# Storing the high and low parts of q and k once each, and assembling the four-group stacks by several loads

### What does this kernel compute?

```python
q = (x @ Wq + bq).reshape(B, S, N_HEAD, HEAD_DIM).transpose(0, 2, 1, 3)
k = (x @ Wk + bk).reshape(B, S, N_HEAD, HEAD_DIM).transpose(0, 2, 1, 3)
v = (x @ Wv + bv).reshape(B, S, N_HEAD, HEAD_DIM).transpose(0, 2, 1, 3)
scores = jnp.einsum('bhqd,bhkd->bhqk', q / math.sqrt(HEAD_DIM), k)
scores = scores + attention_bias              # the first attention alone
scores = jnp.where(src_mask, -jnp.inf, scores)  # the second: causal mask
probs = jax.nn.softmax(scores, axis=-1)
ctx = jnp.einsum('bhqk,bhkd->bhqd', probs, v)
```

### What was edited?

Each head's array in DRAM goes from 128 rows to 64, high above low. A projection tile is stored by two stores in place of four. The stacks in SBUF stay as they were: q by two loads of the 64 rows, giving (high, low, high, low), and k by three loads, 64, 32 and 32 rows, giving (high, low, low, high); the pairing of groups still gives the four products.

```diff
--- before.py
+++ after.py
@@ -69,6 +69,22 @@
     eng.nop(nofuse=True)
 
 
+def load_q_stack(sp, target, source, semaphore):
+
+    for at in (0, 2 * DH):
+        sp.dma_start(target[at:at + 2 * DH], source).then_inc(semaphore, DMA)
+
+
+def load_k_stack(sp, target, source, semaphore):
+
+    sp.dma_start(target[0:2 * DH], source).then_inc(semaphore, DMA)
+    sp.dma_start(target[2 * DH:3 * DH], source[DH:2 * DH]).then_inc(semaphore, DMA)
+    sp.dma_start(target[3 * DH:4 * DH], source[0:DH]).then_inc(semaphore, DMA)
+
+
+Q_LOADS, K_LOADS = 2, 3
+
+
 class Chain:
 
 
@@ -143,7 +159,7 @@
 
         self.rows = [dram(f"rows{n}", [B * S, D]) for n in range(2)]
 
-        self.qk = [{n: dram(f"{n}_stack_rows{layer}", [B * H, P, S]) for n in "qk"} for layer in range(2)]
+        self.qk = [{n: dram(f"{n}_stack_rows{layer}", [B * H, 2 * DH, S]) for n in "qk"} for layer in range(2)]
 
         self.v = [dram(f"v{layer}", [NBG, S, P]) for layer in range(2)]
 
@@ -504,11 +520,10 @@
             def _(sp):
                 def load_q(it, pair):
                     rows = qk["q"][bass.ds(it * HG, HG), :, 256 * pair:256 * (pair + 1)]
-                    sp.dma_start(q_pair[:, pair % 2, :, :].bitcast(F32), rows.rearrange("h p s -> p h s")
-                                 ).then_inc(q_in[pair % 2], DMA)
+                    load_q_stack(sp, q_pair[:, pair % 2, :, :].bitcast(F32), rows.rearrange("h d s -> d h s"), q_in[pair % 2])
 
                 def load_k(it, g, j):
-                    sp.dma_start(k_stack[:, g % 2, j, :].bitcast(F32), qk["k"][it * HG + j, :, :]).then_inc(k_in[j], DMA)
+                    load_k_stack(sp, k_stack[:, g % 2, j, :].bitcast(F32), qk["k"][it * HG + j, :, :], k_in[j])
 
                 def load_values(it, g):
                     sp.dma_start(values[:, g % 2, :, :], v_dram[it].rearrange("(k p) f -> p k f", p=P)
@@ -582,9 +597,9 @@
                     pair, j, half = place(u)
                     tile = 2 * pair + half
                     if u % 8 == 0:
-                        pe.wait_ge(q_in[pair % 2], DMA * (2 * it + pair // 2 + 1))
+                        pe.wait_ge(q_in[pair % 2], Q_LOADS * DMA * (2 * it + pair // 2 + 1))
                     if pair == 0 and half == 0:
-                        pe.wait_ge(k_in[j], DMA * (it + 1))
+                        pe.wait_ge(k_in[j], K_LOADS * DMA * (it + 1))
                     need(pe, biased, number - 1)
                     bank = SCORES[u % 2]
                     if not by_pool(u):
@@ -945,9 +960,8 @@
             def _(sp):
                 def load_head(it, g, j):
 
-                    for stack, name in ((q_stack, "q"), (k_stack, "k")):
-                        sp.dma_start(stack[:, g % 2, j, :].bitcast(F32), qk[name][it * HG + j, :, :]
-                                     ).then_inc(qk_in[j], DMA)
+                    load_q_stack(sp, q_stack[:, g % 2, j, :].bitcast(F32), qk["q"][it * HG + j, :, :], qk_in[j])
+                    load_k_stack(sp, k_stack[:, g % 2, j, :].bitcast(F32), qk["k"][it * HG + j, :, :], qk_in[j])
 
                 def load_values(it):
                     sp.dma_start(values[:, :, :],
@@ -1043,7 +1057,7 @@
                     phase, pair, j, half = place(u)
                     tile, n = 2 * pair + half, keys(u) * P
                     if phase == 0 and half == 0 and u % WIDE == 0:
-                        pe.wait_ge(qk_in[j], DMA * QK_DMAS * (it + 1))
+                        pe.wait_ge(qk_in[j], (Q_LOADS + K_LOADS) * DMA * (it + 1))
                     need(pe, biased, number - 1)
                     if not causal and g == 0 and j == 0:
                         pe.wait_ge(mask_made, r * KT + tile + 1)
@@ -1336,7 +1350,7 @@
                 need(act, v_stored[i % 2], DMA * (2 * n + (i - 8) // 2))
                 act.activation(out_v[:, i % 2, :], psum[:, BANKS[i % 2], :], ACT.Copy).then_inc(values_out, 1)
                 return
-            need(act, qk_stored[i % 2], 4 * DMA * (4 * n + i // 2))
+            need(act, qk_stored[i % 2], 2 * DMA * (4 * n + i // 2))
             act.activation(out_h[:, i % 2, :].bitcast(F32R), psum[:, BANKS[i % 2], :], ACT.Identity,
                            bias=qk_bias[:, i:i + 1]).then_inc(high_out, 1)
 
@@ -1351,8 +1365,7 @@
             if i < 8:
                 sp.wait_ge(taken, 8 * n + i + 1)
                 heads = bass.ds(b * H + HG * (i % 4), HG)
-                sources = (out_h, out_h, out_l, out_l) if i < 4 else (out_h, out_l, out_h, out_l)
-                for group, src in enumerate(sources):
+                for group, src in enumerate((out_h, out_l)):
                     rows = qk["qk"[i // 4]][heads, DH * group:DH * (group + 1), TB * half:TB * (half + 1)]
                     sp.dma_start(rows.rearrange("h d s -> d h s"), src[:, i % 2, :]).then_inc(qk_stored[i % 2], DMA)
             else:
@@ -1363,7 +1376,7 @@
 
         def sp_end(sp):
             for i in range(2):
-                sp.wait_ge(qk_stored[i], 4 * DMA * 4 * NB)
+                sp.wait_ge(qk_stored[i], 2 * DMA * 4 * NB)
                 sp.wait_ge(v_stored[i], DMA * 2 * NB)
 
         pieces = Pieces()
```

### What did one profiled run look like?

One profiled execution on the slowest core, in us unless ns is written; L12 is line 12 of the kernel. 1 busy time (PEld: TensorE's weight loads), 2 busy tenths in 40 slices (PEclk: granted clock), 3 DMA queues, 4 the chain that ended last, 5 costly groups with the idle time before them and its releaser, 6 DMA issues. The chain is left out here.

```text
span 4533.1 us, 79945 instructions
## 1 busy us (share of the span) xinstructions
PE 4041.6 (89%) x25192; PEld 3025.7 (67%) x25192; DVE 2639.7 (58%) x5400; ACT 2085.9 (46%) x3805; POOL 1727.4 (38%) x1570
## 2 busy tenths in 40 slices
PE   2677879999999996999999798898889959999999
PEld 1565656666666665788888676655555647888887
DVE  6777658888888884333333233287878844333332
ACT  2222258888788872211221122288878832111111
POOL 3112158988888872222222100055545511111111
PEclk6888899999999998999999899899999979999999
DMA  3455699999999963100010177632323231000000
GB/s 128 167 196 203 214 338 342 329 337 335 319 329 340 327 239 116 40 28 29 29 36 30 61 261 269 247 113 96 137 96 137 99 107 51 29 31 31 28 28 19
DMA packets 388225, 713.33 MB, mean 157 GB/s; under 512 B 32260, under 2 KB 184324, under 8 KB 387720
## 3 DMA queue, kind: packets, MB, share of 16 engines
q1 hardware_dynamic: 387848, 708.80, 44.3%
HBM read 515.73 MB, written 192.95 MB: 156 GB/s over the span
## 5 line engine op out<-in xcount | busy, mean ns | idle before, releaser
L772 POOL TENSOR_TENSOR bias<-bias,mask 128x1024 f32<-128x1024 f32 x384 | 812.8, 2152 | 6.5 <-DMA bias<-bias 4.2
L2169 DVE TENSOR_TENSOR ff_act_l<-ff_act_full,ff_act_h 128x512 fp32r<-128x512 f32 x256 | 220.3, 861 | 992.7 <-POOL ff_act_h L2137 992.7
L2105 ACT ACTIVATE ff_act_full<-psum,ff_b 128x512 f32<-128x512 f32 x256 | 176.3, 689 | 1242.9 <-PE psum L92 1242.9
L665 DVE CUSTOM_DVE_ANT_0 shifted<-psum,bias 128x1024 f32<-128x1024 f32 x512 | 620.6, 1212 | 60.1 <-PE psum L597 46.5
L2137 POOL TENSOR_SCALAR ff_act_h<-ff_act_full 128x512 fp32r<-128x512 f32 x256 | 166.0, 649 | 1263.7 <-ACT ff_act_full L2105 1263.7
L719 ACT ACTIVATE weights<-shifted,least 128x1024 f32<-128x1024 f32 x512 | 589.9, 1152 | 88.3 <-DVE least L665 81.5
L607 PE MATMUL psum<-ident,weights 128*128 128x128 f32 x4096 | 557.9, 279 | 8.4 <-issue 5.2
L607 PEld LDWEIGHTS psum<-ident,weights 128*128 128x128 f32 x4096 | 445.6, 141 | 162.9 <-issue 138.1
L1236 POOL TENSOR_SCALAR normal<-weights,inverse 128x896 f32<-128x896 f32 (+7 forms) x512 | 380.7, 747 | 337.9 <-DVE inverse L1157 234.5
L1182 ACT ACTIVATE weights<-shifted,least 128x896 f32<-128x896 f32 (+7 forms) x512 | 397.0, 776 | 97.0 <-DVE least L1138 82.9
L1138 DVE CUSTOM_DVE_ANT_0 shifted<-psum,ahead 128x896 f32<-128x896 f32 (+7 forms) x512 | 381.6, 746 | 68.8 <-PE psum L1057 39.6
(11 more groups left out here) (215 smaller groups left out, 7225.0 us busy)
## 6 DMA issues: line engine op xcount, KB each, us to landing
bias<-bias SPq DMA_DIRECT2D x512, 512.0 KB, 5.9
k_stack<-k_stack_rows SPq DMA_DIRECT2D x128, 512.0 KB, 7.1
q_stack_rows<-out_h SPq DMA_DIRECT2D x128, 256.0 KB, 2.5
q_stack_rows<-out_l SPq DMA_DIRECT2D x128, 256.0 KB, 2.6
k_stack_rows<-out_h SPq DMA_DIRECT2D x128, 256.0 KB, 2.5
k_stack_rows<-out_l SPq DMA_DIRECT2D x128, 256.0 KB, 2.6
q_pair<-q_stack_rows SPq DMA_DIRECT2D x64, 512.0 KB, 6.4
q_stack<-q_stack_rows SPq DMA_DIRECT2D x64, 512.0 KB, 6.8
```

Source lines behind the costliest of these rows:

```text
L665: dve.tensor_tensor_reduce(out=shifted[:, u % 2, :], in0=psum[:, bank:bank + 2, :].rearrange("p b n -> p (b n)"), in1=bias[:, u % RING, :] ...
L772: pool.tensor_tensor(bias[:, u % RING, :], bias[:, u % RING, :], mask[:, tile, :], ALU.add).then_inc(summed, 1)
```

### How long did it take before?

| | us |
|---|---|
| median of 3 runs | 4541.96 |
| lowest and highest | 4533.09, 4544.65 |
| profiled execution: its own time | 4534.91 |
| profiled execution: span | 4533.1 |

### What did the forecast say?

TensorE was taken to bound the biased attention, busy 400.00 of 400.00 us with DMA at 0.95. Minus 40 us for the stores and plus 4 us for load issues gave 4505 us, range 4475 to 4540.

### Faster or slower?

Change in run time: +2.6%.

| | before | after |
|---|---|---|
| median of 4 runs, us | 4543.31 | 4653.86 |
| lowest and highest | 4533.09, 4549.42 | 4642.25, 4675.69 |
| profiled execution: time, span | 4534.91, 4533.1 | 4675.69, 4673.8 |

The changed kernel takes 1.0256 times as long, 95% interval 1.0229 to 1.0283: slower by about 111 us. The profiled execution is the longest of its four, some 22 us over their median, so differences of its stages are read a little large.

The account below looks back on a forecast made before the run.

Parts of the forecast that it names:

- The stores: Both projections: shorter waits for the two-deep store buffer save about 15 us in the second and 25 in the first, 40 together.
- More issues at the start of each attention: Before the first scores of each attention: three more load issues of 0.6 us each, plus 4 us in all.
- later loads stay hidden: Both attentions: later loads, issued a whole group ahead, add nothing if smaller loads cost what the large ones did.
- The rival: Biased attention: loads filling 64 or 32 rows run at half rate, some 7 us a group, about 4610 us; slower, chance 0.1.

### Why was the prediction wrong?

**The main cause of the measured outcome.** The kernel became 111 us slower (4653.86 against 4543.31 us) because the loads that put the q and k stacks together each fill rows of only one half of SBUF's 128 rows, and with such loads in the queue the DMA engines need more time for the same bytes. In the biased attention they had been at 0.94 of their time, so there was no room for it. With the same loads in number and size, but their rows spread over all 128, the kernel took 4503.24 us, 30 us less than the kernel before; with the split loads alone and the stores of the kernel before it took 4695.27 us, 162 us more.

**The stores: the sum right, its split not.** The prediction took the wait for the stores of a two-deep buffer out of both projections and counted 15 us in the second and 25 us in the first, 40 us in all. The stages became 23 and 17 us shorter; the agreement of the sum is luck, as two misses of 8 us cancel. With two stores a tile and whole loads (a kernel that computes the scores of other products with the same amount of work) it took 4489.97 us, 44 us less. In the second projection ScalarE's wait for the buffer went from 112.7 to 10.9 us and that of TensorE's weight loads from 16.6 to 0.9; where the other 7 us came from was not followed. In the first TensorE's matmuls still stood 23.6 us behind the low part, of the 33.5 of which 25 had been counted as gone.

**More issues at the start of each attention, 4 us: right.** From the first load of q to the first scores it took 11.5 us before and 13.0 after in the biased attention, 5.0 and 7.2 in the causal one: 3.7 us together.

**The step that failed.** The forecast was 4505 us, faster than before. The step was the sentence that later loads stay hidden and that nothing shows as long as the smaller loads cost what the large ones did: the prediction put this term at nothing. In its place the biased attention went from 1104.8 to 1271.6 us, and the DMA engines' share of 900 us inside it from 0.94 at 331 GB/s to 0.99 at 289 GB/s. The prediction saw the risk, named it as the way to the other side (loads of 64 or 32 rows at half the rate), and gave being slower a chance of 0.1. The DMA share of 0.95 that it had read should have given it more weight.

**The rival was the better forecast, but its sum was too low.** It had q and k as 4 of 21 MB a group of four heads and half the rate for them, and came to 7 us a group and about 4610 us. By these terms the share of 0.95 becomes 0.95 x (1 + 4/21) = 1.13, so that a group of 67 us grows by 9 us, 16 groups by some 140, and the kernel takes about 4645 us, near the 4653.86 measured. The traces bear the half rate out as a total. Over the stage a group kept the DMA engines busy for 0.92 x 69.1 = 63.6 us before and 0.96 x 79.5 = 76.3 us after, about 13 us more. Its q and k bytes are eight times 512 KB, 4.2 MB; at the 331 / 0.94 = 352 GB/s of the kernel before they took 12 us. If all of the 13 us is put on them, they took about twice as long, an estimate of 170 GB/s. But it does not all lie in their own packets. Of the packets of 4096 bytes in the 900 us, which are the rows of bias tiles and of k, 9% took over 175 ns before and 41% after, and only 11% of them are rows of k: the untouched bias loads beside them slowed down too.

**A second effect that followed from the first.** TensorE's matmuls stood 83.5 us for q loads in the 900 us looked at, where they had waited for no load before, and its mean granted clock in that stretch fell from 1.00 of 2.4 GHz to 0.95, some of the time being spent at 1.2 GHz: after one such wait of 6.4 us the next two score matmuls took 1.42 us, where the two after them took 0.81. The same 9600 matmuls of the biased attention took 1128.52 us busy where they had taken 1077.58. With the rows spread, the clock was back at 1.00. How much of the loss this adds to the wait for the DMA engines, which were at 0.99 meanwhile, no run separates.

**What decides that a load is slow.** Not only that its rows are neighbours: with the 64-row k load laid across the middle (rows 32 to 95) and the two small ones at the two ends the kernel took 4577.41 us, half of the loss given back. And not the size: four loads of 32 rows a k stack cost 4662.79 us in the order of the rows, but 4624.81 us with lower and upper half in turn. These three kernels leave the layout in DRAM as it is, while spread rows go with alternate rows there, so it is the rows in SBUF that matter. The page "SBUF — State Buffer" of the Trainium skill, section "Door 1: The DMA port swizzle", says that the ports a DMA reaches go by the row number, that rows 0 to 63 reach eight of sixteen and rows 0 to 127 all, and gives 196 against 328 GB/s, a ratio of 1.67. The causal attention agrees with that in size: there the packets of 4096 bytes, which are rows of q and k, took a median of 159 ns before and 267 ns after, 1.68 times, and 159 ns with spread rows. But with the block across the middle they took 268 ns there. Its gain lay in the biased attention (1179.8 us in place of 1271.6), and the rule by halves is not shown to be the whole story. The same page says in its section on two DMAs into both halves that they serialise, with only 6% gained; here these packets took a mean of 252 ns with the halves in turn and 268 ns in the order of the rows, 6% less, and in the whole kernel that was 38 us, about a quarter of the loss. Whether the ports are what the engines stand for no trace here shows.

**What stays open.** The causal attention and what lies behind it took 14 us more after the change. That is not settled: with whole loads and two stores a tile this last stage took 3 us more than before, and with the split loads alone 5 us more, though the DMA share was up there too (0.47 of 400 us in place of 0.31).

### What carries over to other kernels?

Splitting a load of 128 rows into loads of 64 or 32 is not free, even with every byte and packet size kept. Of the remedies tried, letting each load reach over all 128 rows (every second or fourth row) took the whole loss back; a block across the middle for one load of a stack took back half of it, and loads into the two halves in turn a quarter. Here the layout in DRAM could be chosen to match, and most of the saving of the stores was kept: 4503 us, against 4490 with the stores changed alone, as stores of alternate rows landed after 3.7 us in place of 2.6 in the front stage. Before counting on "the loads stay hidden", look at the DMA share of the stage: at 0.94 the loss of rate became the bound and cost 167 us, at 0.31 it cost at most 14.

### What did the runs show of the hardware that was not expected?

- A DMA share near 1 does not mean that the most is being moved: 0.99 came with 289 GB/s after and 0.94 with 331 GB/s before, in the same loop. Share and rate have to be read together.
- Loads that were not touched pay as well: a bias tile of 512 KB landed after a median of 9.0 us in place of 5.9, and GpSimd stood 130.6 us for it in 900 us.
- Every second row of 128 is filled about as fast as all 128: in the biased attention with spread rows the share was 0.94 at 331 GB/s, as with whole loads. In the causal attention it was 0.34 at 115 GB/s, against 0.31 at 118 GB/s with whole loads.
